# Two score streams in one ring of banks, and the routing of one batch moved around the last graph norm

### What is the reference?

```python
x = layernorm(x + attention(x))                    # softmax(q k^T / sqrt(8), causal) v, then Wo
x = layernorm(x + gat(gat(ctx, x), x))             # per batch, 8 heads
# gat: e = leaky_relu(self_i + neigh_j) + MASK * (1 - x_ij); alpha = softmax(e); elu(alpha feat + b)
x = layernorm(x + moe(x))                          # gate softmax, top 2 of 8, gelu(x w1 + b1) w2 + b2
```

### What does the change do?

Plain scores of batches 2 and 3 and all transposed scores take the two banks in the order in which PE computes them, whatever their kind; a unit waits for the reader of the unit two places ahead (`SB_USES`, `s_wait`). The tables of steps change: batch 2's plain scores run in steps 0 to 11 (before 5 to 12), batch 3's in 14 to 25 (23 to 28), three transposed units a step. Loads and splits of the first expert weights come earlier. The wait of `values` for the whole normalised row block becomes a wait for the residual sum. In the last steps batch 2's logits come after the last aggregation, its choice and slots after the last graph norm; batches 1 and 3 use another bank for routing; two memsets go ahead of the scatters.

```diff
-S_STEP = {**spread(2, 5, 3), **spread(3, 23, 4)}
-T_STEP = {**spread(1, 0, 4, 2 * SLOTS), **spread(2, 15, 3), **spread(3, 31, 4)}
+S_STEP = {**spread(2, 0, 2), **spread(3, 14, 2)}
+T_STEP = {**spread(1, 0, 3, 2 * SLOTS), **spread(2, 14, 2), **spread(3, 28, 3)}
-MT_STEP = {2: 13, 3: 29}
-NORM_STEP = {(1, 0): 3, (1, 1): 6, (2, 0): 20, (2, 1): 24, (3, 0): 35, (3, 1): 38}
-OUT_STEP = {1: 7, 2: 25, 3: 39}
-W1_STEP = {11: 0, 13: 1, 15: 2, 17: 3, 19: 4, 21: 5, 27: 6, 29: 7}
+MT_STEP = {2: 12, 3: 26}
+NORM_STEP = {(1, 0): V_STEP[1, 3] + 1, (1, 1): 7, (2, 0): V_STEP[2, 3] + 1, (2, 1): 27, (3, 0): V_STEP[3, 3] + 1, (3, 1): 37}
+OUT_STEP = {1: 7, 2: 28, 3: 38}
+W1_STEP = {7: 0, 9: 1, 11: 2, 13: 3, 16: 4, 19: 5, 22: 6, 25: 7}
...
+def score_uses():
+
+    uses = [(kind, 0, j) for kind in "st" for j in range(HKV * SLOTS)] + [("t", 1, j) for j in range(2 * SLOTS)]
+    for k in range(STEPS):
+        for kind, table in (("t", T_STEP), ("s", S_STEP)):
+            uses += [(kind, b, g * SLOTS + u) for b, g, u in at_step(table, k)]
+    return uses
...
+        def route_bank(b):
+
+            return (OB, SB[0])[b % 2]
...
+        def s_wait(pe, kind, b, j):
+
+            if (kind, b) == ("s", 1):
+                if j >= 2:
+                    pe.wait_ge(s_free, HKV * SLOTS + j - 1)
+                return
+            i = SB_USES.index((kind, b, j))
+            if i >= 2:
+                last, b, j = SB_USES[i - 2]
+                pe.wait_ge(s_free if last == "s" else t_free, b * HKV * SLOTS + j + 1)
...
             inverse_root(norm_x2(3), 2, 2)
+            pool.wait_ge(x2_ready, B)
+            nc.gpsimd.memset(sel[:, :, :], 0.0).then_inc(sel_clear, 1)
+            nc.gpsimd.memset(brow[:, :], 0.0).then_inc(sel_clear, 1)
             for b in range(2, B):
...
+                    if k == 69:
+                        route_logits(2)
...
-                        if k == STEPS - 1:
-                            route_slots(2)
                         graph_norm(LAYERS[li - 2][0])
...
-                    if k == 66:
-                        route_logits(2)
-                    if k == 67:
-                        route_choose(2)
...
             steps()
+            route_choose(B - 2)
             route_logits(B - 1)
+            route_slots(B - 2)
             route_choose(B - 1)
             route_slots(B - 1)
...
-                    wait(pe, x1_ready, b)
+                    wait(pe, sums_read, b)
...
-                    for units, (b, g, u) in slots[:2]:
-                        units(b, g, [u])
+                    for b, g, u in slots_t[:2]:
+                        scores_t(b, g, [u])
                     for b, g in at_step(V_STEP, k):
                         values(b, g)
-                    for units, (b, g, u) in slots[2:]:
-                        units(b, g, [u])
+                    for b, g, u in slots_t[2:]:
+                        scores_t(b, g, [u])
+                    for b, g, u in slots_s:
+                        scores(b, g, [u])
...
-                    if k == 66:
+                    if k == 67:
                         logits(2)
-                    if k == 68:
-                        ranks(2)
```

More of the change, by code:

```diff
@@ L92, in bank_uses @@
     return uses
+def score_uses():
[4 more added lines that the diff above has]
+    return uses
 PB_USES = bank_uses()
+SB_USES = score_uses()
 def decoder_layer(nc, t, out):
@@ L304, in decoder_layer @@
         pv_done = sem("pv_done")
-        o_full, o_free = sem("o_full"), sem("o_free")
+        o_full, o_free, sums_read = sem("o_full"), sem("o_free"), sem("sums_read")
         wo_ready, x1_ready = sem("wo_ready"), sem("x1_ready")
@@ L353, in wait, with s_bank @@
                 eng.wait_ge(sm, value)
-        def s_bank(b, k):
-            return (EB if b == 1 else SB)[k % 2]
+        def route_bank(b):
+            return (OB, SB[0])[b % 2]
+        def s_bank(kind, b, j):
+            if (kind, b) == ("s", 1):
+                return EB[j % 2]
+            return SB[SB_USES.index((kind, b, j)) % 2]
+        def s_wait(pe, kind, b, j):
+            if (kind, b) == ("s", 1):
+                if j >= 2:
[5 more added lines that the diff above has]
+                pe.wait_ge(s_free if last == "s" else t_free, b * HKV * SLOTS + j + 1)
         def pb_bank(*key):
@@ L491, in _ @@
             x_load(3)
+            for e in range(2, 4):
+                w1_load(e)
             max_rows(2)
-            for e in range(2, E):
+            for e in range(4, E):
                 w1_load(e)
@@ L624, in _ @@
             for n in range(UNITS):
+                if n in (30, 38, 62):
+                    inverse_root(norm_x2((30, 38, 62).index(n)), 2, 2)
                 for b in at_step(OUT_STEP, n):
                     inverse_root(norm_x1(b), 2, 0)
-                if n in (30, 38, 62):
-                    inverse_root(norm_x2((30, 38, 62).index(n)), 2, 2)
                 if n == 8:
@@ L668, in step @@
                 store_tile(n - 2, par)
-            pool.wait_ge(x2_ready, B)
-            nc.gpsimd.memset(sel[:, :, :], 0.0).then_inc(sel_clear, 1)
-            nc.gpsimd.memset(brow[:, :], 0.0).then_inc(sel_clear, 1)
             pool.wait_ge(sel_clear, 2)
@@ L720, in exps @@
                         act.wait_ge(pv_done, b * HKV + g - 1)
-                    nc.scalar.activation(PT[:, g % 2, u, :], ps[:, SB[k % 2], :], ACT.Exp,
+                    nc.scalar.activation(PT[:, g % 2, u, :], ps[:, s_bank("t", b, g * SLOTS + u), :], ACT.Exp,
                                          scale=SCALE).then_inc(t_free, 1)
@@ L797, in steps @@
                         copy_x2(X2_STEP[k - 1])
-                    if k - 4 in X2_STEP and k < UNITS or k == 67:
+                    if k - 4 in X2_STEP and k < UNITS or k == 70:
                         route_exp(X2_STEP[k - 4] if k < UNITS else 2)
@@ L812, in copy_x2 @@
                 act.wait_ge(x2_turned, b + 1)
-                nc.scalar.activation(x2T[:, :, :], ps[:, OB, :].rearrange("p (a d) -> p a d", a=2), ACT.Copy
+                nc.scalar.activation(x2T[:, :, :], ps[:, route_bank(b), :].rearrange("p (a d) -> p a d", a=2), ACT.Copy
                                      ).then_inc(x2T_ready, 1)
@@ L930, in maxima @@
                         o, w = mneg[:, 1, par, 4 * gg + 2 * u - 2:4 * gg + 2 * u], 2
-                    nc.vector.tensor_reduce(o, ps[:, s_bank(b, k), :].rearrange("p (h j) -> p h j", h=w), AX.X,
+                    nc.vector.tensor_reduce(o, ps[:, s_bank("s", b, g * SLOTS + u), :].rearrange("p (h j) -> p h j", h=w), AX.X,
                                             ALU.max, negate=True).then_inc(s_free, 1)
@@ L968, in attn_out @@
                 xb = x1[:, b % 3]
-                link(nc.vector.tensor_tensor(xb, ps[:, OB, :].rearrange("p (a d) -> p a d", a=2), x_sb[:, b % 2], ALU.add))
+                nc.vector.tensor_tensor(xb, ps[:, OB, :].rearrange("p (a d) -> p a d", a=2), x_sb[:, b % 2], ALU.add).then_inc(sums_read, 1)
+                dve.wait_ge(sums_read, b + 1)
                 norm_in(xb, 0)
@@ L1066, in steps @@
                     if r == 0 and li >= 2 and LAYERS[li - 2][1] == 1:
-                        if k == STEPS - 1:
-                            route_slots(2)
                         graph_norm(LAYERS[li - 2][0])
+                    for b, half in at_step(NORM_STEP, k):
+                        normalise(b, half)
+                    for b in at_step(OUT_STEP, k):
+                        attn_out(b)
                     for b, g, u in at_step(S_STEP, k):
@@ L1073, in steps @@
                             maxima_parts(b)
[L1074 to L1077, removed]
                     if k == OUT_STEP[2] + 2:
@@ L1090, in steps @@
                             route_slots(X2_STEP[k - 7])
-                    if k == 66:
-                        route_logits(2)
-                    if k == 67:
-                        route_choose(2)
             def route_logits(b):
                 dve.wait_ge(logit_ready, b + 1)
-                nc.vector.tensor_tensor(lg[:, :, :], ps[:, OB, 0:2 * E].rearrange("p (t e) -> p t e", t=2),
+                nc.vector.tensor_tensor(lg[:, :, :], ps[:, route_bank(b), 0:2 * E].rearrange("p (t e) -> p t e", t=2),
                                         bc(gb[:, :], 1, 2), ALU.add).then_inc(logits_read, 1)
@@ L1125, in route_slots @@
                 dve.wait_ge(rank_ready, b + 1)
-                link(nc.vector.tensor_tensor(pos[:, :, :], ps[:, OB, 0:2 * E].rearrange("p (t e) -> p t e", t=2),
+                link(nc.vector.tensor_tensor(pos[:, :, :], ps[:, route_bank(b), 0:2 * E].rearrange("p (t e) -> p t e", t=2),
                                              bc(run[:, :], 1, 2), ALU.add))
-                nc.vector.tensor_tensor(run[:, :], run[:, :], ps[:, OB, 2 * E:3 * E], ALU.add).then_inc(ranks_read, 1)
+                nc.vector.tensor_tensor(run[:, :], run[:, :], ps[:, route_bank(b), 2 * E:3 * E], ALU.add).then_inc(ranks_read, 1)
```

(20 more changed lines are left out.)

### What does the profiler show before the change?

How to read it: one execution, slowest core, us unless ns; L and a number is a source line. 1 busy time by engine, 2 the same in 40 slices (tenths; PEclk the granted TensorE clock), 3 DMA queues, 4 the chain that set the end, 5 groups by cost and what they waited for, 6 DMA issues and landing times.

```text
span 626.1 us, 12529 instructions
## 1 busy us (share of the span) xinstructions
PE 432.8 (69%) x4017; PEld 287.0 (46%) x4018; DVE 417.3 (67%) x1116; ACT 300.6 (48%) x752; POOL 262.1 (42%) x324
## 2 busy tenths in 40 slices
PE   5745877596677886659965665444119999999930
PEld 3512344244444554435543443222117887788820
DVE  4949546547689678998478997935544565565527
ACT  1310531275166993548838585631127556665610
POOL 6000000147266685647669799991400221222112
PEclk9958799599766998879976756555559999999985
DMA  8331200062002323000009100000654666566433
GB/s 235 93 87 35 64 2 1 31 179 67 28 1 71 125 82 131 2 2 1 3 7 343 56 17 18 17 17 1 203 213 175 248 235 228 222 243 243 168 96 132
DMA packets 34681, 64.52 MB, mean 103 GB/s; under 512 B 4788, under 2 KB 27140, under 8 KB 31300
## 3 DMA queue, kind: packets, MB, share of 16 engines
q1 hardware_dynamic: 31384, 57.70, 27.9%
q0 software_dynamic: 1872, 5.13, 2.3%
q10 hardware_dynamic: 1380, 1.12, 0.6%
HBM read 30.49 MB, written 9.20 MB: 63 GB/s over the span
## 4 chain that ended last, share of the span: by engine, by line
PE 40%; DVE 23%; POOL 11%; ACT 8%; issue 7%; DMA 7%; SPq 2%; ACTq 1%; POOLq 0%; DVEq 0%
PE ps L1606 9%; DVE w L931 6%; POOL work L621 6%; PE ps L1381 5%; PE ps L1619 5%; ACT w L721 3%; POOL x_rows L610 3%; PE ps L1621 3%; DVE work L1018 2%; PE ps L1399 2%; POOL grv L618 2%; ACT work L737 2%; PE ps L1455 2%; DVE work L1025 2%; DMA KS<-k_parts 2%
## 5 line engine op out<-in xcount | busy, mean ns | idle before, releaser
L621 POOL TENSOR_SCALAR work<-work,grv 128x256 f32<-128x256 f32 x128 | 142.6, 1124 | 6.3
L931 DVE TENSOR_REDUCE w<-ps 128x2 f32<-128x512 f32 (+1 forms) x96 | 63.1, 686 | 39.9 <-PE ps L1315 35.5
L618 POOL TENSOR_TENSOR grv<-psums,mone 128x2 f32<-128x2 f32 x64 | 48.6, 760 | 72.0 <-ACT work L737 71.6
L1455 PE MATMUL ps<-ident,work 128*128 128x128 f32 x256 | 54.9, 354 | 30.0 <-POOL work L621 25.7
L849 ACT ACTIVATE work<-ps,b1T 128x128 f32<-128x128 f32 x184 | 52.1, 365 | 44.4 <-PE ps L1606 43.7
L721 ACT ACTIVATE w<-ps 128x512 f32<-128x512 f32 x96 | 54.2, 604 | 37.1 <-PE ps L1354 25.3
L746 ACT ACTIVATE work<-ps 128x512 f32<-128x512 f32 x64 | 38.4, 600 | 62.6 <-PE ps L1455 62.6
L1018 DVE SCALAR_TENSOR_TENSOR work<-ps,sself,work 128x256 f32<-128x256 f32 x128 | 55.6, 475 | 19.2 <-ACT work L731 18.9
L737 ACT ACTIVATE work<-work,mx 128x256 f32<-128x256 f32 x128 | 63.9, 507 | 9.3 <-DVE mx L1025 9.0
L1217 DVE TENSOR_TENSOR work<-work 128x512 f16<-128x512 f32 x46 | 31.8, 692 | 45.7 <-ACT work L854 45.7
L1619 PE MATMUL ps<-w,work 128*128 x184 | 61.1, 379 | 0.2 <-DVE work L1217 0.2
(11 more groups left out here) (195 smaller groups left out, 902.5 us busy)
## 6 DMA issues: line engine op xcount, KB each, us to landing
w<-in_w SPq DMA_DIRECT2D x14, 1024.0 KB, 6.9
KS<-w SPq DMA_DIRECT2D x12, 1024.0 KB
work<-w SPq DMA_DIRECT2D x11, 1024.0 KB, 4.6
work<-x_rows SPq DMA_DIRECT2D x23, 129.0 KB, 2.0
work<-in_w SPq DMA_DIRECT2D x2, 1024.0 KB, 8.2
w<-y_rows SPq DMA_DIRECT2D x8, 256.0 KB, 4.3
q_parts<-w SPq DMA_DIRECT2D x8, 192.0 KB, 2.8
w<-q_parts SPq DMA_DIRECT2D x8, 192.0 KB
```

Source lines behind the costliest of these rows:

```text
L618: nc.gpsimd.tensor_tensor(grv[:, n % 2, :], psums[:, n % RING, :], mone[:, :], ALU.pow).then_inc(recip_ready, 1)
L621: ins = nc.gpsimd.tensor_scalar(es[:, n % RING, i, :], es[:, n % RING, i, :], grv[:, n % 2, i:i + 1], None, ALU.mult)
L931: nc.vector.tensor_reduce(o, ps[:, s_bank(b, k), :].rearrange("p (h j) -> p h j", h=w), AX.X, ALU.max, negate=True).then_inc(s_free, 1)
L1455: ins = nc.tensor.transpose(ps[:, pb_bank("p", n), c0:c0 + 128], es[:, n % RING, i, 128 * jt:128 * jt + 128], ident[:, :])
```

### How long did it take before?

| what | us |
|---|---|
| median of 3 runs (lowest, highest) | 631.04 (627.12, 631.25) |
| the profiled execution: its time, its span | 628.02, 626.1 |
| busy: PE, VectorE (DVE), ScalarE (ACT), GpSimd (POOL) | 432.8, 417.3, 300.6, 262.1 |
| values of batch 1 in step 0 (first matmul of L1381 there) | 126.24 |
| residual sum of batch 3, step 39 (L969) | 323.46 |
| last transposition of a scaled tile (L1455) ends | 424.06 |
| first transposition of the expert phase (L1589) | 463.94 |

### What did the forecast say?

VectorE and POOL were taken to limit the first 39 steps in turn, and waits on routing and scatters the tail. 631 - 12 (stream) - 4 (tail) = 615 us, range 602 to 630.

### Did it help?

Change in run time: +0.54%.

| | median us | ratio to the kernel before, 95% interval |
|---|---|---|
| kernel before | 630.32 | |
| kernel after | 634.36 | 1.0054 [1.0033, 1.0075] |

The change made the kernel slower by about half a per cent. The profiled execution of the kernel after has a span of 632.8 us, against 626.1.

The account below looks back on a forecast made before the run.

Parts of the forecast that it names:

- the mixed stream: Graph stream's first 39 steps beside attention, 126.2 to 323.5 us, about 5.0 us a step; 12 us gain counted.
- the tail: From the last scaled tile's copy to the expert phase; routing moved behind aggregation and norm, expert phase about 4 us earlier.
- removes no work: Beside attention: the same 48 maxima spread over 24 steps instead of 14, most beside transposed scores.
- PE's wait for maxima: Beside attention, PE waits 18.0 us in all for VectorE's maxima in the kernel before.
- the even stream: First 39 steps: at mean VectorE load 15 to 16 of 20, about 4.5 us a step, 20 us less; 12 counted.
- the ring: The shared two banks of attention's scores, expected with in-order queues to give back part of the 20 us.
- will give part of it back: Beside attention: in-order queues and the shared two banks return part of the 20 us, leaving 12.
- three waits: Tail: aggregation starts at 427.04 us behind batch 2's logits, bias waits until 431.30, memset for eight scatters until 452.78.
- The way to slower that was named: Mixed steps: PE waits in turn for ScalarE and VectorE, 39 steps cost 0.4 us more each, about 643; slower 0.07.

### Why was the prediction wrong?

The forecast was 615 us, from 12 us gained in the mixed stream and 4 in the tail. The time was 634.36 us, slower than before by a ratio of 1.0054.

**The main cause: a load that had not landed.** The new tables put batch 2's first plain score into step 0, where PE reaches it at 130.3 us; the old ones had it in step 5, at 145.8 us. The loads of its query and key rows are issued only from 120.2 to 127.0 us, behind those of batch 1's maxima, and have landed at about 140.0 us. PE executes in program order and stood still for 9.7 us. Moving the issue of these loads one place up in the sync queue, and nothing else, took the changed kernel from 634.36 to 620.0 us, from a ratio of 1.0054 to one of 0.9867; the same move in the kernel before gave a ratio of 0.9995.

The step of the prediction that failed is the price of moving batch 2's plain scores forward. It held that the change only spreads the maxima and "removes no work", weighed engine loads and PE's wait for maxima, and had no term for the operands of a unit that moves from step 5 to step 0. The trace of the kernel before had what was needed: there the same loads land at 139.3 us, 6.5 us ahead of their first use there, but some 9 us after the moment at which PE reaches that use with the new tables.

The wait cost more than its 9.7 us: the two changed kernels, with and without it, are 10.5 us apart at step 1, 12.7 at step 6 and 14.3 at step 40. Part of this is PE's clock; how much, no run shows. In the window after the wait PE had the lower of its two clocks, 1.2 GHz (granted 0.50), and with the loads early the full 2.4 GHz; the kernel after first, then the one with the loads early:

```profile
142.00:145.00 3.00, 3.00 (x24) 0.99 (x26) 1.98 (x7) 1.19 (x2) 0.00 (x0) 0.50 0.14 52
```

```profile
130.00:133.00 3.00, 2.62 (x39) 1.42 (x39) 1.96 (x7) 1.62 (x5) 2.58 (x3) 1.00 0.02 5
```

The first group of value matmuls after the wait took 2.65 us, the same group without the wait 1.51. The Trainium skill, "TensorE: Matmul & The Clock Gate", section "What's actually happening", says that the throttled clock is the default and activity releases it; the trace agrees, with 0.50 after the idle time and 1.00 without it.

**The gain of the even stream was sized too high: 12 us predicted, about 4 measured.** The prediction took VectorE's mean load of 15 to 16 us in 20 as what an even stream could live on. With the wait removed the changed kernel has a ratio of 0.9867, and the tail's part alone, measured in the kernel before, 0.993. What is left for the ring, the tables and the other changes of the mixed stream, which were not run apart, is 0.9867 / 0.993 = 0.994, about 4 us; the two intervals leave room for some 0 to 8 us, not for 12.

The steps of the kernel without the wait show where it went, against the kernel before: 9.3 us lost in steps 0 to 6, where plain scores came only from step 5 on before; 7.1 won in 6 to 13, which had had nearly all of batch 2's; 3.5 lost in 13 to 20, where batch 3's now run beside transposed scores, two units of each a step; 13.1 won in 20 to 30, where VectorE had been full with batch 3's; 0.6 won in 30 to 40; 2.4 lost later. So at step 40 this kernel was 8.1 us ahead, two thirds of the 12. Besides the 2.4 us of the later steps another 2.0 went in the expert phase, which takes 164.2 us from its first transposition to the end, against 162.2 in the kernel before. These are single traces, and why the later parts are slower is open.

The spreading paid for batch 3 and not for batch 2. Over most of batch 2's old place (146 to 191 us in the kernel before) VectorE was not full. It was nearly so only in the last part, in the window from 180 us (18.67 of 20 us); before that it had room:

```profile
160.00:180.00 20.00, 13.30 (x81) 8.64 (x80) 14.16 (x37) 7.07 (x20) 8.82 (x15) 0.67 0.05 14
```

In their new place these scores come behind step 0's transposed scores and values in PE's order, and VectorE waits 8.1 us for the first of them even with the loads landed. The prediction knew that the in-order queues "will give part of it back" and sized that part too small. Nor did the load become even. VectorE is still full in two windows and idle for 8 of 20 us in a third, in the kernel with the early loads:

```profile
180.00:200.00 20.00, 10.53 (x60) 6.33 (x59) 19.66 (x46) 11.75 (x28) 16.07 (x13) 0.67 0.35 118
...
220.00:240.00 20.00, 17.36 (x181) 9.13 (x182) 19.56 (x45) 15.97 (x36) 14.01 (x14) 0.91 0.22 69
...
280.00:300.00 20.00, 16.00 (x180) 9.35 (x178) 11.73 (x34) 13.54 (x36) 9.43 (x12) 0.91 0.01 2
```

How much of the first two peaks is the weight splits of 2.2 us each, which the change also moved earlier, was not separated by a run.

**The tail was right in time, and two of its three waits carry it.** The prediction read three waits off the timeline: the last aggregation behind one batch's logits, its bias behind that batch's routing choice, the memset behind eight scatters. It expected the last norm 4.5 us and the expert phase about 4 us earlier. Measured from the last tile's copy, both come 4.7 us earlier in the kernel after, and the tail's changes alone took the kernel before from 629.3 us, its median in that comparison, to 624.39 (ratio 0.993). From the end of the last norm to the expert phase it takes 25.9 us in both traces: the memset's move and the routing work that now comes behind the norm leave that stretch as long as it was, so the gain is that of the two waits ahead of the norm.

**The way to slower that was named was not the one.** It was the ring making PE wait in turn for ScalarE and VectorE, for 643 us. The ring is in the 620.0 us kernel too, and PE's largest group of waits for VectorE's maxima fell from 18.0 to 5.7 us with the change.

In sum, as ratios: 0.993 for the tail, 0.994 for ring and tables, 1.0054 / 0.9867 = 1.019 for the wait. The second and third are quotients of measured ratios, so that the three multiply to the measured 1.0054 by the way they are formed; it is a division of the whole and no check of it.

### What carries over to other kernels?

Before a unit of work is moved earlier on an engine that runs in order, look up when its operands land, not when their loads are issued: a load that nobody waited for shows no wait in the profile before, and its place in the queue may become the new limit, as here, where one place in the issue order was worth 12 to 14 us. And an engine's mean load over a long stretch need not be within a schedule's reach: here the 12 us read from it came to about 4. Price the moved work step by step, from where it leaves and where it arrives.

### What was not expected of the hardware?

With the loads behind them held back, the loads of batch 2's rows took 9.57 us from the last issue to the landing while the DMA engines were all but idle: busy shares of 12% and 6% of 16 engines, which is about 2 and 1 of them at work. Part of these loads write each row block to one to three places through a broadcast dimension put first. The Trainium skill, "DMA: Bandwidth & Descriptors", section "Rules for kernel authors", says that a leading broadcast of c copies confines a DMA to at most c engines. The trace agrees with it as far as these two shares go; no run with another order of the dimensions was made.

Loads issued behind others on the same queue still delayed them, by about 4 us: 13.24 us to the landing with the 2 MB of weights right behind, 9.57 without.
